# An edge pass that adds node rows to edge attributes: the addition moved from VectorE into the indirect gather

### What is the reference?

```python
src, dst = edge_index[0], edge_index[1]
msg = jax.nn.relu(h[src] + edge_attr)
aggr = jax.ops.segment_sum(msg, dst, num_segments=n)
z = (1.0 + eps) * h + aggr
...
# the fourth layer needs the plain sum of the attributes too
messages = x[src] + edge_attr
aggr = jax.ops.segment_sum(messages, dst, num_segments=x.shape[0])
```

### What does the change do?

The gathers of the edge pass carry an addition and write onto what the slots hold. SP loads the attributes twice, into `attr[h]` as before and into `rows[h]`, the latter after the relu that last read the slots. The relu reads `rows[h]` and writes `msgs[h]`, and waits for the gathers and for the matmuls that last read `msgs[h]`. VectorE's addition is gone.

```diff
 @block.scalar
+                    for h in range(2):
+                        act.sem_inc(relued[h], 1)
...
                             for h in range(2):
-                                act.wait_ge(message[h], n + 2)
-                                nc.scalar.activation(msgs[h], msgs[h], ACT.Relu).then_inc(relued[h], 1)
+                                act.wait_ge(gathered[h], n * 16 * ST + 16 * ST)
+                                act.wait_ge(summed[h], n * SG + SG)
+                                nc.scalar.activation(msgs[h], rows[h], ACT.Relu).then_inc(relued[h], 1)
...
 @block.gpsimd
                             if edges:
-                                pool.wait_ge(message[h], n + 1)
+                                pool.wait_ge(placed[h], n * 32 + 32)
...
                             for t in range(ST):
                                 pool.indirect_dma_start(
                                     rows3[h][:, t, :], None, table,
-                                    bass.IndirectOffsetOnAxis(ap=net.index[:, k, h * ST + t:h * ST + t + 1], axis=0)
+                                    bass.IndirectOffsetOnAxis(ap=net.index[:, k, h * ST + t:h * ST + t + 1], axis=0),
+                                    compute_op=ALU.add if edges else ALU.bypass
                                 ).then_inc(gathered[h], 16)
...
 @block.sync
+            def load_attributes(to, sem, i, h):
+                # the two DMAs of 512 KB of a half, as before, into `to`
...
                             sp.wait_ge(summed[h], n * GPH + GPH)
-                            # the two DMAs into attr[h], then_inc(attr_loaded[h], 16) each
...
+                            load_attributes(attr[h], attr_loaded[h], i, h)
+                            sp.wait_ge(relued[h], n + 1)
+                            load_attributes(rows[h], placed[h], i, h)
...
 @block.tensor
                         else:
-                            pe.wait_ge(ready[h], n + (2 if ready is message else 1))
+                            pe.wait_ge(ready[h], n + 2)
+                        if edges:
+                            pe.wait_ge(attr_loaded[h], n * 32 + 32)
...
 @block.vector
-            if attention or edges:
+            if attention:
                 for h in range(S):
                     dve.sem_inc(message[h], 1)
...
-                    elif edges:
-                        dve.wait_ge(gathered[h], n * 16 * ST + 16 * ST)
-                        dve.wait_ge(attr_loaded[h], n * 32 + 32)
-                        nc.vector.tensor_tensor(msgs[h], rows[h], attr[h], ALU.add).then_inc(message[h], 1)
```

More of the change, by code:

```diff
@@ L634, in aggregate @@
     summed = name("summed")
-    message, attr_loaded, relued = name("message"), name("attr"), name("relued")
+    message, attr_loaded, relued, placed = name("message"), name("attr"), name("relued"), name("placed")
     added = net.sem(f"{tag}_added")
@@ L688, in _ @@
                 return
+            def load_attributes(to, sem, i, h):
+                lane = "(q p k) f -> p q (k f)"
+                slots = to.rearrange("p (q f) -> p q f", q=GPH)
+                edge = net.dram["edge_attr_128"]
+                at = (2 * i + h) * HALF * TILE
+                sp.dma_start(slots[:, 0:2, :], edge[bass.ds(at, 2 * GE), :].rearrange(
+                    lane, q=2, p=P)).then_inc(sem, 16)
+                if h == 0:
+                    sp.dma_start(slots[:, 2:4, :], edge[bass.ds(at + 2 * GE, 2 * GE), :].rearrange(
+                        lane, q=2, p=P)).then_inc(sem, 16)
+                    return
+                with sp.If(i < NIT - 1):
+                    more = nc.s_assert_within(at + 2 * GE, 0, E - 2 * GE)
+                    sp.dma_start(slots[:, 2:4, :], edge[bass.ds(more, 2 * GE), :].rearrange(
+                        lane, q=2, p=P)).then_inc(sem, 16)
+                with sp.Else():
+                    rest = E - (NGRP - 2) * GE
+                    sp.dma_start(slots[0:rest // GT, 2, :], edge[E - rest:E, :].rearrange(
+                        "(p k) f -> p (k f)", k=GT)).then_inc(sem, 16)
             if edges:
```

### What does the profiler show before the change?

The page is one execution under the profiler, slowest core; times in us unless marked ns, Lnnn a source line. Parts: engine busy times, 40 slices in busy tenths (PEclk is TensorE's granted clock), DMA queues, the critical chain, the costliest instruction groups (busy, mean ns, idle before and its releaser), DMA issues. The chain is left out here.

```text
span 15482.7 us, 120523 instructions
## 1 busy us (share of the span) xinstructions
PE 6717.0 (43%) x30243; PEld 5792.4 (37%) x30244; DVE 3298.6 (21%) x6629; ACT 824.7 (5%) x1247; POOL 9400.7 (61%) x9860
## 2 busy tenths in 40 slices
PE   3444443444444455200000059995555555633333
PEld 2444443333333333200000048863555555333333
DVE  3333221111122222100000034443111111411111
ACT  1000000000000000000000010022000000200000
POOL 1777777777767777677775510002666665177777
PEclk8555555555555555555555555566555555755555
DMA  2222222222222222233333122213222223122222
GB/s 87 55 55 55 55 52 53 55 55 55 55 55 63 65 65 64 75 110 110 110 110 103 12 74 95 100 63 106 83 86 86 84 85 105 60 62 62 60 61 60
DMA packets 593155, 1124.64 MB, mean 73 GB/s; under 512 B 220825, under 2 KB 364384, under 8 KB 566578
## 3 DMA queue, kind: packets, MB, share of 16 engines
q0 software_dynamic: 307488, 624.42, 16.5%
q1 hardware_dynamic: 285622, 499.73, 9.5%
HBM read 904.32 MB, written 218.95 MB: 73 GB/s over the span
## 5 line engine op out<-in xcount | busy, mean ns | idle before, releaser
L677 POOL DMA_INDIRECT work<-rows_a,index x4704 | 4502.2, 957 | 1603.6 <-issue 1473.3
L748 PE MATMUL psum<-onehot,work 128*128 128x64 f32 x12544 | 2839.2, 417 | 3666.3 <-DMA work<-rows_a,index 2569.4
L748 PEld LDWEIGHTS psum<-onehot,work 128*128 128x128 f32 x12544 | 2699.0, 325 | 3788.5 <-issue 3786.5
L677 POOL DMA_INDIRECT work<-rows_b,index x3136 | 3081.6, 983 | 1437.2 <-issue 964.6
L748 PE MATMUL psum<-onehot,regionB 128*128 128x64 f32 x6272 | 1527.7, 425 | 1162.4 <-ACT regionB L658 695.5
L748 PEld LDWEIGHTS psum<-onehot,regionB 128*128 128x128 f32 x6272 | 1410.2, 330 | 1265.3 <-DVE regionA L840 1046.6
L1184 POOL DMA_INDIRECT work<-attention_rows,index x1568 | 1480.7, 944 | 553.3 <-issue 501.8
L840 DVE TENSOR_TENSOR regionA<-regionA,psum 128x64 f32 x2352 | 507.9, 216 | 4372.0 <-PE psum L748 4337.2
L182 POOL COPY work<-regionB 128x500 f32 (+1 forms) x75 | 45.4, 606 | 2023.2 <-DVE regionB L561 2023.2
L762 PE MATMUL psum<-onehot,regionB 128*4 128x64 f32 (+1 forms) x6272 | 1148.7, 365 | 0.0
L762 PEld LDWEIGHTS psum<-onehot,regionB 128*4 128x4 f32 (+1 forms) x6272 | 1002.0, 226 | 46.2
(11 more groups left out here) (252 smaller groups left out, 4670.3 us busy)
## 6 DMA issues: line engine op xcount, KB each, us to landing
gathered_rows<-work SPq DMA_DIRECT2D x98, 1088.0 KB, 4.2
work<-gathered_rows SPq DMA_DIRECT2D x98, 1088.0 KB, 4.9
regionB<-in_edge_attr SPq DMA_DIRECT2D x195, 512.0 KB, 4.5
work<-rows_a,index POOLq DMA_INDIRECT x4704, 2.5
work<-rows_b,index POOLq DMA_INDIRECT x3136, 2.5
work<-attention_rows,index POOLq DMA_INDIRECT x1568, 2.6
x_transposed<-regionA SPq DMA_DIRECT2D x75, 250.0 KB, 6.0
rows_a<-regionC SPq DMA_DIRECT2D x50, 250.0 KB
```

What stands on the lines that cost most here:

```text
L677: pool.indirect_dma_start(rows3[h][:, t, :], None, table, bass.IndirectOffsetOnAxis(ap=net.index[:, k, h * ST + t:h * ST + t + 1], axis=0) ...
L748: last = nc.tensor.matmul(bank_of(h, q, 0), msgs3[h][:, t, 0:D], onehot[:, h * ST + t, :], start=(k == 0), stop=(k == GT - 1))
```

### How fast was the old version?

| | |
|---|---|
| time, median of 3 (range) | 15478.97 us (15474.57 to 15481.78) |
| profiled execution: its own time | 15484.77 us |
| profiled execution: span | 15482.7 us |
| the edge pass, about | 10690 to 13140 us of the span |
| busy in that stretch: PE, DVE, ACT, POOL | 1363, 475, 187, 1579 of 2450 us |
| granted TensorE clock in it | 0.50 |
| DMA in it: mean busy share, rate | 0.29, 86 GB/s |

### What was expected?

The prediction took one half's refill loop as the new bound: 48.7 us plus 2 to 3 for accumulating gathers, about 51.2 against 49.2. 49 periods of +2 us are +98 us; forecast 15580 us, range 15400 to 15830.

### What happened to the run time?

Change in run time: +3.7%.

| | before | after |
|---|---|---|
| time, median of 8 | 15475.67 us (15465.9 to 15482.82) | 16044.9 us (16037.64 to 16059.62) |
| ratio to before, 95% interval | | 1.0369 (1.0358 to 1.038) |
| profiled execution: span | 15482.7 us | 16041.7 us |
| first relu to last relu of the edge pass | 2387.8 us | 2940.4 us |
| that, for two halves (times 2/97) | 49.2 us | 60.6 us |

The account below looks back on a forecast made before the run.

Parts of the forecast that it names:

- a hole of 6.78 us: Edge pass, GpSimd: idle once per period until VectorE, held in its addition, stages the next indices; 6.78 us, removed by the change.
- a stall of 2.3 us: Edge pass, GpSimd: delay caused by VectorE's addition, about 2.3 us, removed by the change.
- 2 to 3 us per turn for descriptors and landing: Edge pass: estimated extra for accumulating gathers, which also read their destination; lifts the 48.7 us turn to about 51.2.
- the turn of one half: Edge pass: one half's cycle of gathers, landing, relu, matmuls, loads and GpSimd's restart; 48.7 us before the accumulating gather's extra.
- relu and matmuls: Part of one half's turn: relu 1.9 us, 0.2 to the matmuls, 14.1 from matmuls until SP issues; 16.2 together.
- The refill loop: Edge pass, each half: slot loads wait for relu and matmuls, gathers wait for the loads; 48.7 us against 49.2 before.
- landing of the last gather: Part of one half's turn: from the last gather to the landing of its data, 3.6 us.
- loads with restart: Part of one half's turn: 2 MB of loads in 8.1 us, then GpSimd's restart 0.9; 9.0 together.
- The strongest way to the other side: Edge pass: accumulating gathers cost as plain ones, loads land in 6 us; turn 46.6 us, time 15352 us; chance of faster 0.22.
- a gather 0.3 us dearer on GpSimd: Edge pass, GpSimd: the case of a costlier accumulating gather behind the range's upper part, up to 15830 us.

### Why was the prediction wrong?

The main cause of the measured outcome: in this kernel an indirect gather that adds takes GpSimd 1.55 us instead of 0.945 us, and GpSimd issues all 1568 of them in the edge pass. 32 of them, 1.59 us in the mean with those that a comparison on VectorE stretches and 0.30 us apart, fill a period of 60.6 us, against 49.2 us before. With only the gathers' addition taken out again, the changed kernel took 15546 us instead of 16045; with only that addition put into the old kernel, it took 16290 us (one execution) instead of 15473.

- **The bound before and what is removed: right.** The prediction said that GpSimd's work plus a hole of 6.78 us and a stall of 2.3 us made up the 49.2 us, and that GpSimd alone would need 42. The changed kernel with plain gathers and no second load took 15117 us, and a period was 41.8 us.
- **The step that failed: "I estimate 2 to 3 us per turn for descriptors and landing".** That was its price for the accumulating gather. No row of the old trace had one, and no number of it stands behind the estimate. It measured 0.61 us for each gather, so 9.7 us for the 16 of a half and 19.4 us for a period. The landing grew little: from a gather's start to the landing of its data the median rose from 2.5 to 3.3 us, and 0.6 us of that is the longer gather itself. At the end of a half it even shrank, from 3.6 us after the last plain gather's end to 1.8 us after the last accumulating one's.
- **A second step fell with it: what bounds the pass.** The prediction charged the dearer gather to the turn of one half, where only 16 of them count. But GpSimd serves both halves, so 32 count. One half's turn with the longer gathers is about 57 us, an estimate from measured parts (16 gathers of 1.85 us, 1.8 to landing, 16.3 for relu and matmuls, 9.2 for loads and restart), less than GpSimd's 60.6. With the addition kept in the gathers and the second load left out, the kernel stayed at 16035 us, so that loop was not the bound. The test to make was on the shared engine: 32 surcharges against the 7.2 us between 42 and 49.2 us. From 0.22 us per gather on, GpSimd alone eats up all that was won. Both steps were needed to miss so far: with the measured 0.61 us, but 16 times in a turn of 48.7 us, the prediction's sum comes to 58.5 us and some 15935 us, an estimate still 110 us below the measured time.
- **The refill loop: right as a mechanism, 1.8 us too short.** This is the turn in which a half's slots get new attributes only after its relu and matmuls. The prediction summed it to 48.7 us; in the changed kernel with plain gathers, where it is the bound, a period was 50.5 us and the time 15546 us, 73 us above before. In the changed kernel itself it was hidden behind GpSimd's 60.6 us. The terms: landing of the last gather 4.5 us where 3.6 was taken, gathers 20.6 where 19.9, relu and matmuls 16.3 where 16.2, loads with restart 9.2 where 9.0.
- **The strongest way to the other side: refuted.** It had an accumulating gather at the price of a plain one and loads in 6 us, for 15352 us. Even with plain gathers the loads with restart took 9.2 us and the time was 15546 us.
- **The range.** Its top, 15830 us, was set by a gather 0.3 us dearer on GpSimd; the chip's 0.61 us lies at twice that. The direction was right, the size (+101 us forecast over the 15479 us then known, +569 measured) was not.

### What carries over to other kernels?

Moving an addition into the DMA does not make it free: here it took 2.3 us per half off VectorE, which had time to spare, and put 9.7 us per half onto GpSimd, which had 7.2 us to spare in a whole period. Price the issuing engine first, for all that it issues in a period and not for one buffer's turn; an operand that the trace at hand has never shown wants a wide range. And a data dependency through a slot (load it, then add onto it) sets a loop of its own: here, with gathers at the old price, the refill cost 429 us.

### What did the runs show of the hardware?

The median length of an accumulating gather on GpSimd was the same, 1551 ns, for 128 rows of 512 and of 256 bytes, and 1422 ns for 64 rows of 512 bytes; a plain gather of 128 rows of 512 bytes took 945 ns. The Trainium skill, "DMA: Bandwidth & Descriptors", section "SWDGE vs HWDGE vs iDMA", states that for DMAs issued from GpSimd a program on that engine computes the descriptors, and that accumulating is to be had on this path alone. The independence from bytes agrees with it: it fits that GpSimd's time goes into describing the transfer. That most of the time stays at half the rows is measured too; what it goes into, no run here shows.

The DMA side changed as well. The DMA view's line of the gathers' queue, for the edge pass of the kernel before and then of the one after, with packets, MB and the time that packets took as a share of 16 engines' span; the first window is 2450 us long, the second 3010 us:

```profile
q0 software_dynamic: 50176, 102.86, 16.8%
```

```profile
q0 software_dynamic: 225792, 102.86, 28.3%
```

The same 102.86 MB went in 144 packets per gather instead of 32 (each count divided by 1568 gathers). 16.8% of 2450 us is 412 us, 28.3% of 3010 us is 852 us, so this queue's packets occupied the DMA engines about twice as long. That bounded nothing here: they took less than a third of the time, and GpSimd went from gather to gather in 0.30 us.

The last gather of a half landed late when bulk loads had just been issued. Over the pass of the changed kernel with plain gathers the median from start to landing was 2.5 us, but the last one of the half in the timeline took 5.4 us. With plain gathers and 2 MB of loads begun 3.9 us before the last gather's start, the data of the last gather arrived 4.5 us after its end; in the changed kernel, where the last load was issued 8.3 us ahead of the last gather, ScalarE started 1.8 us after its end. The same page of the Trainium skill, section "Issuing engines are not separate DMA queues", states that DMAs started by different engines run interleaved on the same 16 DMA engines; the 4.5 and 1.8 us agree, though the two kernels differ in the kind of gather as well.

VectorE's comparison, with both inputs in SBUF, stretches the gather that it meets: 2.01 us beside it (11616.51) against 1.55 in the timeline of the kernel after. The Trainium skill, "SBUF — State Buffer", section "Who interferes with whom", states that a VectorE instruction with two SBUF inputs contends with a GpSimd instruction that reads SBUF. The trace agrees, with 0.46 us here, and in the kernel before with a gap of 2.10 us in place of 0.30 next to VectorE's addition.
